# Two narrow attentions on one core: the value products put ahead of the output projection, the second one's sixteen groups written out without a loop, and four pieces moved on VectorE, GpSimd and the DMA queue

## The edit

Six edits, all in `narrow_attention` but for the new helper:

1. `values` of one block back goes ahead of `project_output` of two blocks back on PE, in both attentions.
2. `straight` writes out all 16 groups; the latent attention uses it on PE, ACT, DVE, POOL and SP. The first attention keeps `groups`.
3. `stack` sends the two high copies as soon as ACT has made the high part, and waits for the low part only ahead of the DMAs that carry it.
4. On DVE the statistics of `lat` stay where they were, and its normalisation (which waits for POOL's root) goes behind `output_lo` and the first `take_max`.
5. On DVE `residual` goes behind the next groups' `norm_stats`, `norm_rows` and `rms_rows`.
6. On POOL `squares` goes between the rotary sum of the keys and their low part; it was behind both.

```diff
+def straight(engine, body, width=2):
+    for c in range(NG):
+        body((None, c), c % 2, c + 1 < NG, c + 2 < NG)
...
-            groups(engine, lambda g, p, nxt, nxt2: [step(g, p, b, nxt, nxt2) for b in range(GB)])
+            once(engine, lambda g, p, nxt, nxt2: [step(g, p, b, nxt, nxt2) for b in range(GB)])
             finish()
+        once = straight if latent else groups
...
         def stack(engine, g, p, what):
-            if what == "q":
-                engine.wait_ge(rope_lo, lin(g, 2, 1)) if latent else engine.wait_ge(evac, use(g, "q") + 1)
-            else:
-                engine.wait_ge(rope_lo, lin(g, 2, 2)) if latent else engine.wait_ge(evac, use(g, "k") + 1)
-            settle(engine, c)
             wait(engine, s_ready, lin(g, 2 * GB, -2 * GB))
             settle(engine, c)
-            for r in range(3):
+            engine.wait_ge(hi_made, hi_count(g, what + "s" if latent else what))
+            settle(engine, c)
+            lows = {"q": 2, "k": 1}
+            for r in (0, 3 - lows[what], lows[what]):
+                if r == lows[what]:
+                    if what == "q":
+                        engine.wait_ge(rope_lo, lin(g, 2, 1)) if latent else engine.wait_ge(evac, use(g, "q") + 1)
+                    else:
+                        engine.wait_ge(rope_lo, lin(g, 2, 2)) if latent else engine.wait_ge(evac, use(g, "k") + 1)
+                    settle(engine, c)
...
                 scores(g, p, b, 0)
+                if before:
+                    values(gp, pp, bp)
                 if two:
                     project_output(*two)
-                if before:
-                    values(gp, pp, bp)
...
                 elif what == "lat":
-                    dve.wait_ge(used, u + 1)
-                    for b in range(GB):
-                        dve.bn_stats(lstats[:, b, :], pP[:, b * LAT:(b + 1) * LAT]).then_inc(lat_st, 1)
-                    for b in range(GB):
-                        dve.wait_ge(lat_st, lin(g, GB, b + 1))
-                        settle(dve, c)
-                        dve.bn_aggr(laggr[:, b, :], lstats[:, b, :]).then_inc(lat_agg, 1)
                     dve.wait_ge(lat_rstd, lin(g, 1, 1))
...
-                if what:
+                if what == "lat":
+                    latent_stats(gw)
+                elif what:
                     part(what, gw, (p + far) % 2)
                 if two:
                     output_lo(*two)
                 if more:
                     take_max(gn, bn, 0)
-                if two:
-                    residual(*two)
+                if what == "lat":
+                    part(what, gw, (p + far) % 2)
                 if b == 0 and nxt2:
                     norm_stats(shift(g, 2))
                 if b == 1 and nxt2:
                     norm_rows(shift(g, 2))
                 if latent and b == 2 and nxt2:
                     rms_rows(shift(g, 2))
+                if two:
+                    residual(*two)
...
-            def rope(what, g):
+            def rope(what, g, between=None):
...
                     pool.tensor_tensor(t1[:, k, :], t1[:, k, :], t2[:, k, :], ALU.add).then_inc(rope_sum, 1)
+                    if between:
+                        squares(between)
                     pool.wait_ge(rope_sum, lin(g, 2, 1 + k))
...
-            groups(sp, group, 4)
+            once(sp, group, 4)
```

More of the change, by code:

```diff
@@ L711, in part, with latent_stats @@
                                       ALU.add).then_inc(evac, 1)
+            def latent_stats(g):
+                dve.wait_ge(used, use(g, "lat") + 1)
+                for b in range(GB):
+                    dve.bn_stats(lstats[:, b, :], pP[:, b * LAT:(b + 1) * LAT]).then_inc(lat_st, 1)
+                for b in range(GB):
+                    dve.wait_ge(lat_st, lin(g, GB, b + 1))
+                    settle(dve, c)
+                    dve.bn_aggr(laggr[:, b, :], lstats[:, b, :]).then_inc(lat_agg, 1)
             def take_max(g, b, half):
@@ L772, in begin @@
                         take_max((None, 0), 0, 0)
+                    if what == "lat":
+                        latent_stats((None, k))
                     part(what, (None, k), k)
@@ L891, in step @@
                     if what:
-                        rope(what, gw)
-                if b == 1 and nxt2:
-                    squares(shift(g, 2))
+                        rope(what, gw, shift(g, 2) if what == "ks" and nxt2 else None)
             pool.wait_ge(zeroed, 3)
```

## What the kernel has to compute

```python
x = x + _L0_xattn_ref(_layernorm(x), ctx, ctx, ...)   # 16 heads of 8, keys from a context of 77 rows
x = x + _L0_ffn_ref(_layernorm(x), ...)               # rmsnorm -> latent attention -> mixture of experts

def mla_attention(x, ...):
    q = (x @ Wq.T).reshape(b, t, 16, 8)
    latent = layernorm(x @ Wdkv.T, ln_g, ln_b)        # 64 features
    k = (latent @ Wuk.T) ...;  v = (latent @ Wuv.T) ...
    q = apply_rope(q);  k = apply_rope(k)
    attn = softmax(where(causal, q k^T / sqrt(8), -inf))
    return (attn @ v) @ Wo.T
```

## Where the time went without the edit

| | us |
|---|---|
| median of 3 runs | 1976.58 (1973.33 to 1977.42) |
| profiled execution, span from first to last instruction | 1970.2 |
| what lies between the span and the median | 6.4 |
| first narrow attention, first L416 to the last groups | 39 to 387 |
| latent attention, start of group 0 to start of group 14 | 441.21 to 885.14 |

### One profiled run, no edit

The page is one execution under the profiler, slowest core; times in us unless marked ns, Lnnn a source line. Parts: engine busy times, 40 slices in busy tenths (PEclk is TensorE's granted clock), DMA queues, the critical chain, the costliest instruction groups (busy, mean ns, idle before and its releaser), DMA issues. The chain is left out here.

```text
span 1970.2 us, 63623 instructions
## 1 busy us (share of the span) xinstructions
PE 1504.9 (76%) x22193; PEld 1114.2 (57%) x22194; DVE 1354.8 (69%) x3761; ACT 1174.0 (60%) x2992; POOL 791.4 (40%) x836
## 2 busy tenths in 40 slices
PE   3888888838878887878324995888888886699991
PEld 2666666515555555556223782666666665587780
DVE  4778777548777777776553664778788876566665
ACT  2666666615444544445423993987888784477770
POOL 1000000023232322221584562447766666776661
PEclk9999999959999999999556996999999897799995
DMA  2222121000010100010012221001111000233227
GB/s 81 61 59 66 57 60 48 25 17 31 21 34 19 34 20 33 19 33 18 27 42 74 77 67 48 23 23 45 45 33 36 30 31 31 79 92 103 74 75 258
DMA packets 119870, 100.93 MB, mean 51 GB/s; under 512 B 18355, under 2 KB 111030, under 8 KB 119632
## 3 DMA queue, kind: packets, MB, share of 16 engines
q1 hardware_dynamic: 97712, 67.62, 11.8%
q0 software_dynamic: 12928, 25.60, 3.7%
q10 hardware_dynamic: 8992, 4.47, 0.8%
HBM read 43.30 MB, written 32.96 MB: 39 GB/s over the span
## 5 line engine op out<-in xcount | busy, mean ns | idle before, releaser
L2623 POOL DMA_INDIRECT e_back<-e_out_rows,e_G x142 | 150.2, 1057 | 73.1 <-issue 51.1
L1584 ACT ACTIVATE w_weights<-w_pS,w_ng 128x77 f32<-128x77 f32 x512 | 157.9, 339 | 25.5 <-DVE w_ng L1682 25.3
L717 DVE TENSOR_REDUCE m_mx<-m_pM 128x8 f32<-128x1024 f32 x128 | 155.5, 1215 | 22.5 <-PE m_pM L409 22.2
L568 ACT ACTIVATE m_PT<-m_pS 128x1024 f32<-128x1024 f32 x128 | 130.4, 1019 | 59.4 <-PE m_pS L438 58.1
L1192 POOL DMA_INDIRECT e_rows<-re_R,re_index x128 | 128.9, 1007 | 63.5 <-issue 38.8
L568 ACT ACTIVATE a_PT<-a_pS 77x1024 f32<-77x1024 f32 x128 | 130.5, 1019 | 29.3 <-PE a_pS L438 25.3
L2644 DVE TENSOR_TENSOR e_gl<-e_g,e_gh 128x512 f16<-128x512 f32 x142 | 98.3, 692 | 58.6 <-ACT e_g L2599 54.6
L831 POOL TENSOR_SCALAR a_var<-a_aggr 128x4 f32<-128x4 f32 x16 | 3.1, 193 | 307.2 <-DVE a_aggr L643 307.2
L717 DVE TENSOR_REDUCE a_mx<-a_pM 128x8 f32<-128x616 f32 x128 | 101.3, 792 | 34.2 <-PE a_pM L409 34.2
L1804 POOL TENSOR_TENSOR w_weights<-w_weights,w_rec 128x616 f32<-128x616 f32 x64 | 77.9, 1217 | 107.1 <-DVE w_rec L1686 106.8
L1584 ACT ACTIVATION_READ_ACCUMULATOR w_weights<-w_pS,w_ng 128x1 f32 x512 | 113.5, 222 | 0.0
(11 more groups left out here) (401 smaller groups left out, 5688.8 us busy)
## 6 DMA issues: line engine op xcount, KB each, us to landing
e_G<-e_rows SPq DMA_DIRECT2D x106, 132.0 KB, 2.3
e_B<-e_back SPq DMA_DIRECT2D x16, 512.0 KB, 6.9
X<-in_x SPq DMA_DIRECT2D x16, 256.0 KB, 3.0
Qs<-a_qh SPq DMA_DIRECT2D x128, 32.0 KB
Qs<-m_qh SPq DMA_DIRECT2D x128, 32.0 KB
Ks<-m_kh SPq DMA_DIRECT2D x32, 128.0 KB
YW<-e_back SPq DMA_DIRECT2D x16, 256.0 KB, 3.2
w_stage<-in_late SPq DMA_DIRECT2D x16, 256.0 KB
```

The lines of the kernel that those rows point to most:

```text
L568: act.activation(PT[:NK, b % 2, 8 * half:8 * half + 8, :], pS[:NK, :, :], ACT.Exp, scale=float(1.0 / np.sqrt(HD))).then_inc(exp_done, 1)
L717: dve.tensor_reduce(out=mx[:, 8 * half:8 * half + 8], in_=pM[:, :, :NK], op=ALU.max, axis=AX.X).then_inc(m_max, 1)
L1584: ac = act.activation(weights[:, b % 2, n, :], pS[:, n // HB, n % HB, :KC], ACT.Exp, bias=ng[:, b % 2, n:n + 1], scale=float(WD) ** -0.5, ...
L2623: pool.indirect_dma_start(out=back, out_offset=bass.IndirectOffsetOnAxis(ap=G[:, r, s, D:D + 1].bitcast(I32), axis=0), in_=out_rows[:, r, ...
```

## A guess before measuring

No engine is full, so the prediction took the order of work and its waits as the bound. Latent groups 56, group 14 2, first attention 13 and its start 1 sum to 72 us: 1976.58 to 1904.6, range 1886 to 1930.

## Timing with the edit

New time over old: 0.9592, so faster.

The changed kernel takes 1897.24 us (median of 4 runs, 1891.22 to 1898.67), the kernel before beside it 1977.0 (4 runs, 1973.33 to 1979.67). The ratio is 0.9592, 95% interval 0.9564 to 0.9619: 80 us less, where 72 were predicted. The profiled execution has a span of 1889.4 us, 80.8 less than the 1970.2 of before, and a device time of 1891.22. So only 1.8 us lie outside the span; most of the 6.4 us that the prediction put there were the distance of one execution from the median.

What follows compares the result with a forecast made beforehand.

Steps and rivals of the forecast that it cites:

- Loop turns and dips: Latent attention: writing out the loop removes issue waits and clock dips, 22.1 us over 14 groups; lower bound 9.6.
- Block 3: Latent attention: `m_ol` no longer waits behind the normalisation, next block starts 1.2 us earlier a group; bounds 0.6 and 1.79.
- The hold of 0.4 us: Latent block 3: later normalisation and `residual` delay the `latT` transposes on PE by 0.4 us.
- Block 2: Latent attention: earlier root on POOL removes PE's wait for `m_xn`, 1.0 us a group; bounds 0.7 and 1.13.
- The DMAs: Latent attention: SP's queue starts behind `qh`, keys land about 1.05 us earlier, their wait stays near 0.5.
- the clean group of 27.7 us: Latent group without loop turn or clock dip: 30.13 us falls to 27.7; bounds 26.6 and 28.8.
- That `kl` comes later is hidden: Latent block 2: `kl` comes up to 0.7 us later, hidden because SP is still issuing the queries.
- Blocks 0 and 1: Latent attention: short waits for `m_ol` give 0.1 us for each block; bounds 0 and 0.3.
- The first attention: Filled waits for `a_ol` give 13 us, bounds 3 and 23.6; the keys' wait at its start shortens about 0.9.
- 3 (written-out code starves PE): Latent attention: instruction fetches make PE wait, three waits a group cancel the gain (1976), four give 1999; chance 0.03.
- Rival 1: Latent attention: keys become the bound, group 29.2 us, 51 us gained in all, about 1925; chance 0.20.
- Rival 2: More comes back: no key wait, latent group 26.8 us, first attention gives 20, 92 us in all, 1885; chance 0.10.

Runs made afterwards that it cites:

- POOL's queue: Changed kernel, with the latent attention's four DMAs of the queries' low part issued by POOL in place of SP: 1886.83 us, ratio 0.9557.
- both additions: Changed kernel, with the first attention also written out and POOL issuing the latent attention's four low-query DMAs: 1876.46 us, ratio 0.9499.

## Afterwards

### Why the prediction was right

The forecast was 1904.6 with 1886 to 1930; 1897.24 was measured, and the mechanism was that of the forecast. By its own terms:

- **Loop turns and dips (edit 2).** The four waits went. Alone the edit gave 14 us, between the lower bound of 9.6 and the 22.1 that was counted for it; the rest of the 22.1 came from the shorter waits of block 3, as the text supposed: with edit 2 alone the 14 groups still stand 9.8 us above 14 clean ones (30.84 on average against 30.14), for a slow clock in block 3 of six groups; in the changed kernel only group 9 of the 14 has it.
- **Block 3 (edits 1 and 4).** Under-sized. 1.2 us were taken, and a block with a short wait for its keys went from 8.58 (781.58 to 790.16) to 6.80 (group 4, with 0.25 us of it), 1.78 less; without any such wait it takes 6.55 (the kernel without edit 6). The hold of 0.4 us for the late normalisation was near: PE waits 0.34 for it. What the text took for fixed was the wait for the keys. Before, it cost nothing, because PE then waited for `m_ol` anyway: with 0.44 us of it (group 12) the block took 8.59, with 1.15 (group 13) 8.59 too. Now that this wait is gone, block 3 takes 6.55 plus the whole wait for the keys. And the edit that does it is 4: in the latent attention edit 1 is worth nothing.
- **Block 2 (edits 5 and 6).** 1.0 was predicted, 8.07 to 7.03 measured.
- **The DMAs (edit 3).** The place was right and so was the first part of the sum: the keys land 21.67 us into the group (586.20 to 607.87) where it was 22.60, 0.93 earlier for 1.05. The remaining wait is 0.8 us on average, for the 0.5 given. But the clean group of 27.7 us left no room for waits of up to 2.3 us, some with a slow clock behind them. A group whose keys come nearly in time takes 27.1 us (6.53 + 6.76 + 7.03 + 6.80), the average is 27.66. That the average met the 27.7 is luck, two errors that cancel: block 3 under-sized by 0.6, late keys left out at 0.54. And the edit is worth 32 us by the medians, twice what 1.1 us a group would make.
- **That `kl` comes later is hidden (edit 6).** Right. What the text did not see is that block 2's gain runs straight into the queue: 0.76 of 1.12 us are lost again.
- **Blocks 0 and 1.** 0.2 was predicted for the two; against a group without a turn or a dip (6.81 and 6.69) they are 0.21 shorter (6.53 and 6.76).
- **The first attention.** 14 us with its start were taken, 18.9 measured; 0.75 of it at the start (37.27 to 36.52), where about 0.9 was put; in the loop block 2 gave 0.69 for 0.65, block 0 0.33 for 0.2, block 1 0.12 for 0.1. The sizes were near, the cause half wrong: they were put down to edit 1, with edit 5 as a small cost (0.05 in block 3). Block 2's part is edit 1's own, but in blocks 0 and 1 edit 1 alone loses more than that, and with edit 5 it gains.

Of the rivals, 3 (written-out code starves PE) shows nowhere: no issue wait stands among the latent attention's. Rival 1 (the keys become the bound) is in the trace, at half the price of the 20.4 us between the forecast and its 1925: 10 us, by what POOL's queue gave back. By the text's own sign, a wait of 1.5 us or more, it holds in 3 of 15 groups (7, 9 and 14). Against it stood that the wait for the keys was only 0.6 us before. That was read from two groups; the view of all of them, from which the earlier trace rows are, has this line too, which the text passed over:

```profile
PE m_pM L404 <- DMA Ks<-m_kh: 15.5, 15, 3.3
```

Rival 2 (more comes back) asked for a first attention 20 us shorter and for a latent group of 26.8 us without a wait for the keys. The first attention gave 18.9, and the group without the wait is what POOL's queue shows (26.91). Taken away one at a time, edits 1 to 6 cost 7, 13, 32, 22, 23 and 3 us, together 100 for a change worth 80. The medians alone do not make that excess certain, for each of the six is uncertain by some 8 us. The traces show where one lies: in the first attention taking edit 1 away costs 13.8 us and taking edit 5 away 17.8, for 18.2 that the two give with edit 3, since edit 1 leans on 5. That all that shortens the latent group also leans on edit 3, which keeps the queue from being later still, is argued; no run takes it away together with another.

What stays open is why single DMAs are slow. In the groups of the changed kernel with a wait for the keys, but for group 9, PE goes on 1.6 to 1.7 us after the last key DMA's issue ends (606.26 to 607.87 in group 6), and three of the longer waits stand where an issue itself took longer: the four of `ql` 3.78 us in group 1 and 3.36 in group 8, for 2.81 in most, and the last key DMA 2.19 in group 7, for 0.53. In group 9 the issues are as short as elsewhere and PE goes on only after 3.2 (689.92 to 693.12). What lengthens an issue or a landing no run separates.

### What to carry to other kernels

Before moving an instruction ahead on one engine, look at who waits for what it displaces: here the displaced product fed an add that stood ahead of independent work on DVE, and the gain came only when that work was moved in front of it. When all engines of a pipelined stage get shorter, a DMA queue that issues one by one does not; add up its issues (15 of some 0.7 us in a group of 27) and give an idle engine a share. A wait that costs nothing because another ends later, as that for the keys did before, is paid in full once the other is gone. Price a wait of 2 us on PE at more than itself, because the clock behind it may be the slow one.

### What the runs showed of the hardware

The clock can stay low for long behind a short wait. In the profiled execution with both attentions written out PE waited 1.37 us for the keys at 339.49, near the end of the first attention. The stretch up to there, and the one from there to the last block's first matmul:

```profile
335.00:339.80 4.80, 3.35 (x77) 2.46 (x72) 2.96 (x8) 2.63 (x3) 0.00 (x0) 1.00 0.23 70
339.80:365.88 26.08, 25.50 (x324) 17.70 (x324) 12.00 (x30) 12.29 (x17) 0.00 (x0) 0.51 0.04 12
```

PE was busy for 25.50 of 26.08 us and ran all of it at 1.2 GHz. The kernel with both additions had the same code there and no such stretch. That execution took 1900.13 us, the slowest of its five. The profile without edit 3 shows the same behind its wait of 1.30 us at 349.20; a wait of 0.76 us at the same place in the changed kernel is followed by none.

A turn of a loop costs PE nothing or 2.3 to 3.5 us, depending on how many instructions the turn holds (1419, against 1732 and 2838, matmuls and weight loads alone). The first attention's loop, which does turn freely, still costs 0.79 us a group in 21.26, for a reason that is only argued. A plain DMA of this shape takes SP 0.72 us to issue (5.77 for 8) and POOL 0.56 (2.23 for 4), if the records of the two engines mean the same.
